# Head sums of key-value products moved to the matrix engine, in an attention and feed-forward layer

### What does this kernel compute?

```python
x = x + layernorm(attn(layernorm(x)))
x = x + layernorm(ffn(layernorm(x)))
# attn, for each token by itself; 16 heads of 8 numbers, halves of 4
Q, K, V = rms(x, g1) @ Wq.T, @ Wk.T, @ Wv.T
pQ, pK = elu(Q), elu(K)
kv = einsum('bshe,bshd->bsed', pK, V) * SCALE       # 8x8, summed over the 16 heads
w  = einsum('bshe,bsed->bshd', pQ, kv)              # e < 4 gives w1, e >= 4 gives w2
attn = 0.8 * rms_per_head(w1 - lmb * w2, g2)
attn = rms(attn, g3) + attn
out  = gelu(attn @ W1.T) @ W2.T + attn
# ffn, with ternary weights of 128x512 and 512x512
h = silu(x @ w1.T * s1) * (x @ w2.T * s2)
h = gelu(h @ h1.T * t1); h = gelu(h @ h2.T * t2); y = h @ w3.T * s3
```

### What does the change do?

The sum over heads goes from DVE to PE: the products are laid out with the head outermost, and PE adds them with an identity into a PSUM bank, for both tiles of a pair at once. `w_products` reads the sum from PSUM and runs on DVE for all 8 tiles (before: 4 on POOL). For tiles 4 to 7 the products are first added in halves (`kv_halves`), and the query products of tiles 6 and 7 likewise (`w_halves`). The factor of the second query half moves from a scaled identity to the queries. The token gain (`token_gains`, `tokens`) becomes a factor made on ACT and one multiplication. The rounded weights are written by DMA instead of by ACT and DVE. The eight PSUM banks become one pool with a list of uses for each; the two projections of a gate chunk share one bank. `x` is loaded in three transfers instead of four. All lists are rewritten; PE's list has fewer `keep_clock`.

```diff
     KV = HD * HD
-    KV_RING = 2
-    MISC_BANKS = 2
-    FFN_BANKS = 3
+    KV_RING = 4
+    KV_HALVED = (4, 5, 6, 7,)
+    W_HALVED = (6, 7,)
...
         def take_kv_products(engine, compute, t):
 
             p = t // PAIR
             engine.wait_ge(elu_ready, p + 1)
             if t >= KV_RING:
-                engine.wait_ge(kv_ready, t - KV_RING + 1)
-            k_ap = qkv_sb[:, t, E:QK].rearrange("p (e h) -> p e h", h=H)[:, :, None, :].broadcast_to([PT, HD, HD, H])
-            v_ap = qkv_sb[:, t, QK:].rearrange("p (d h) -> p d h", h=H)[:, None, :, :].broadcast_to([PT, HD, HD, H])
-            compute.tensor_tensor(kv_prods[:, t % KV_RING, :].rearrange("p (e d h) -> p e d h", d=HD, e=HD),
-                                  k_ap, v_ap, ALU.mult).then_inc(kv_prods_ready[t], 1)
+                engine.wait_ge(kv_ps_ready, (t - KV_RING) // PAIR + 1)
+            k_ap = qkv_sb[:, t, E:QK].rearrange("p (h e) -> p h e", h=H)[:, :, :, None].broadcast_to([PT, H, HD, HD])
+            v_ap = qkv_sb[:, t, QK:].rearrange("p (h d) -> p h d", h=H)[:, :, None, :].broadcast_to([PT, H, HD, HD])
+            compute.tensor_tensor(kv_prods[:, t % KV_RING, :].rearrange("p (h e d) -> p h e d", d=HD, e=HD),
+                                  k_ap, v_ap, ALU.mult
+                                  ).then_inc(kv_prods_ready[t] if t in KV_HALVED else kv_pair_ready[p], 1)
...
+        def take_kv_halves(engine, compute, t):
+
+            engine.wait_ge(kv_prods_ready[t], 1)
+            half = KV * H // 2
+            first, second = kv_prods[:, t % KV_RING, 0:half], kv_prods[:, t % KV_RING, half:]
+            compute.tensor_tensor(first, first, second, ALU.add).then_inc(kv_pair_ready[t // PAIR], 1)
+
+        def take_w_halves(engine, compute, t):
+
+            engine.wait_ge(w_prods_ready, t + 1)
+            half = H * KV // 2
+            first, second = w_prods[:, t % W_RING, 0:half], w_prods[:, t % W_RING, half:]
+            compute.tensor_tensor(first, first, second, ALU.add).then_inc(w_halved[t], 1)
+
+        def take_second_queries(engine, compute, p):
+
+            engine.wait_ge(elu_ready, p + 1)
+            engine.wait_ge(lambda_ready, 1)
+            second = qkv_sb[:, pair(p), E // 2:E]
+            compute.tensor_scalar(second, second, minus_lambda, None, ALU.mult).then_inc(q_ready[p], 1)
 
         def take_w_products(engine, compute, t):
 
-            engine.wait_ge(kv_ready, t + 1)
+            engine.wait_ge(kv_ps_ready, t // PAIR + 1)
+            engine.wait_ge(q_ready[t // PAIR], 1)
             if t >= W_RING:
-                engine.wait_ge(attn_ready, t - W_RING + 1)
+                engine.wait_ge(attn_ready[(t - W_RING) // PAIR], PAIR)
             q_ap = qkv_sb[:, t, 0:E].rearrange("p (e h) -> p e h", e=HD)[:, :, :, None].broadcast_to([PT, HD, H, HD])
-            kv_ap = kv_sb[:, t, :].rearrange("p (e d) -> p e d", d=HD)[:, :, None, :].broadcast_to([PT, HD, H, HD])
+            kv_ap = kv_bank(t // PAIR)[:, t % PAIR, :].rearrange("p (e d) -> p e d", d=HD)[:, :, None, :].broadcast_to([PT, HD, H, HD])
             compute.tensor_tensor(w_prods[:, t % W_RING, :].rearrange("p (e h d) -> p e h d", e=HD, h=H),
-                                  q_ap, kv_ap, ALU.mult).then_inc(w_prods_ready[t], 1)
+                                  q_ap, kv_ap, ALU.mult).then_inc(w_prods_ready, 1)
 
         def take_heads(engine, compute, p):
...
+        def take_tokens(engine, compute, p):
+
+            engine.wait_ge(token_factor_ready, p + 1)
             engine.wait_ge(attn_2_ready[p], 1)
-            engine.wait_ge(gains_ready, 2)
-            compute.tensor_tensor(attn_2g[:, pair(p), :], attn_2[:, pair(p), :],
-                                  token_gain[:, None, :].broadcast_to([PT, PAIR, E]), ALU.mult
-                                  ).then_inc(attn_2g_ready[p], 1)
+            compute.tensor_tensor(attn_3[:, pair(p), :], attn_2[:, pair(p), :], token_factor[:, pair(p), :], ALU.mult
...
+            for n in names:
+                sp.wait_ge(w_loaded[n], 16)
+                sp.dma_start(w_hi[n][:, :].bitcast(f32), w_full[n][:, :]).then_inc(w_hi_ready[n], 16)
...
-            constants(); rstd("in", 0); rstd("in", 1); rstd("in", 2); kv_products(1); gains(); lambda_identity()
-            w_products(0); scale_w3(); scales(); centre_w23(); kv_products(3); rstd("in", 3); w_products(2)
-            kv_products(5); token_gains(0); token_rstd(0); kv_products(6); w_products(5); token_gains(1)
-            token_rstd(1); rstd("attn", 0); w_products(7); rstd("mid", 0); rstd("attn", 1); token_rstd(2)
...
+            constants(); scales(); rstd("in", 0); rstd("in", 1); rstd("in", 2); rstd("in", 3); gains()
+            second_queries(0); kv_products(5); second_queries(1); kv_halves(5); kv_products(4); kv_halves(7)
+            centre_w23(); token_rstd(0); token_rstd(1); tokens(1); token_rstd(2); w_halves(6); rstd("attn", 0)
+            rstd("attn", 1); rstd("mid", 0); rstd("mid", 1); token_rstd(3); rstd("attn", 2); low("gate", 0, 0)
...
+            def token_factors(p):
+
+                if p == 0:
+                    act.wait_ge(gains_ready, 2)
+                    act.wait_ge(small_ready, 3)
+                act.wait_ge(tok_rstd_ready, p + 1)
+                for t in tiles(p):
+                    last = nc.scalar.activation(token_factor[:, t, :], token_gain[:, :], ACT.Identity, bias=ones_col[:, 0:1],
+                                                scale=tok_rstd[:, t:t + 1])
+                last.then_inc(token_factor_ready, 1)
...
-            gain_centre(); statistics_in(0); copy_x_t(0); statistics_in(1); copy_x_t(1); statistics_in(2)
-            statistics_in(3); copy_x_t(3); elu(0); lambda_products(); kv_products(0); kv_sums(0); lambda_sum()
-            kv_sums(1); elu(1); weights_high(0); w23_sum_of(); w_products(1); kv_products(2); kv_sums(2); elu(2)
-            kv_sums(3); kv_products(4); head_sums(0); gain_heads(0); w_products(3); heads(0); kv_sums(4); elu(3)
-            kv_sums(5); flag(); tokens(0); head_sums(1); gain_heads(1); w_products(4); kv_sums(6); heads(1); w_products(6)
-            kv_products(7); tokens(1); kv_sums(7); block_residual(0); gain_heads(2); head_sums(2); w_sums(6)
-            w_sums(7); normalise_mid(0); heads(2); head_sums(3); xn2_high(0); block_residual(1); xn2_low(0)
-            gain_heads(3); token_gains(2); heads(3); tokens(2); normalise_mid(1); copy_attn_3t(2); silu(0, 0)
...
+            gain_centre(); statistics_in(0); statistics_in(1); statistics_in(2); statistics_in(3); lambda_products()
+            copy_x_t(3); copy_x_t(1); elu(0); kv_products(0); kv_products(1); elu(1); kv_products(2); kv_products(3)
+            scale_w3(); lambda_sum(); elu(2); second_queries(2); w_products(0); w_products(1); w_products(2)
+            w_products(3); elu(3); kv_halves(4); kv_products(7); second_queries(3); head_sums(0); gain_heads(0)
+            w23_sum_of(); heads(0); w_products(4); w_products(5); gain_heads(1); head_sums(1); kv_products(6)
+            heads(1); tokens(0); kv_halves(6); head_sums(2); copy_attn_3t(0); gain_heads(2); heads(2); w_products(6)
+            copy_attn_3t(1); flag(); w_products(7); w_halves(7); tokens(2); block_residual(0); block_residual(1)
+            head_sums(3); copy_attn_3t(2); normalise_mid(0); gain_heads(3); xn2_high(0); xn2_low(0); heads(3)
+            normalise_mid(1); xn2_high(1); xn2_low(1); silu(0, 0); silu(0, 1); gate(0, 0); gate(0, 1); tokens(3)
+            high("gate", 0, 1); silu(0, 2); gate(0, 2); silu(0, 3); gate(0, 3); block_residual(2); low("gate", 0, 3)
...
+            def kv_sums(p):
+
+                wait_bank_read(pe, "kv", p)
+                pe.wait_ge(kv_pair_ready[p], PAIR)
+                heads_left = H // 2 if PAIR * p in KV_HALVED else H
+                first = PAIR * p % KV_RING
+                parts = kv_prods[:, first:first + PAIR, :].rearrange("p t (h g) -> p t h g", h=H)
+                for h in range(heads_left):
+                    last = nc.tensor.matmul(kv_bank(p), ident[:, :], parts[:, :, h, :], start=(h == 0),
+                                            stop=(h == heads_left - 1))
+                last.then_inc(kv_ps_ready, 1)
+
+            def w_sums(t):
+
+                if t in FIRST_SUMS:
+                    wait_bank_read(pe, "attn", t // PAIR)
+                if t in W_HALVED:
+                    pe.wait_ge(w_halved[t], 1)
                 else:
-
...
-                pe.wait_ge(w_prods_ready[t], 1)
+                    pe.wait_ge(w_prods_ready, t + 1)
+                parts_left = HALF if t in W_HALVED else HD
                 parts = w_prods[:, t % W_RING, :].rearrange("p (e g) -> p e g", e=HD)
-                for e in range(HD):
-                    last = nc.tensor.matmul(tile_of(attn_ps, t), (ident if e < HALF else lam_ident)[:, :], parts[:, e, :],
-                                            start=(e == 0), stop=(e == HD - 1))
-                last.then_inc(attn_ready, 1)
```

(153 more changed lines are left out.)

301 lines of the change are left out of this document (131 added, 170 removed), and 11 rows, old and new, of tables (BANK_USES, FFN_USES).

### What did one profiled run look like?

One profiled execution on the slowest core, in us unless ns is written; L12 is line 12 of the kernel. 1 busy time (PEld: TensorE's weight loads), 2 busy tenths in 40 slices (PEclk: granted clock), 3 DMA queues, 4 the chain that ended last, 5 costly groups with the idle time before them and its releaser, 6 DMA issues.

```text
span 123.2 us, 2015 instructions; the slowest of 8 cores (120.1 to 123.2 us)
## 1 busy us (share of the span) xinstructions
PE 96.3 (78%) x706; PEld 88.8 (72%) x706; DVE 83.0 (67%) x162; ACT 67.3 (55%) x181; POOL 67.2 (55%) x90
## 2 busy tenths in 40 slices
PE   5966299789608937964778989799999999999900
PEld 5942276769508936953667879799999999999900
DVE  0072299969999999979998997879945972100110
ACT  1225307997077216516689788688577533644320
POOL 4044069989996891587447658446643614521020
PEclk9999959999975699999999999999999999999995
DMA  1669971000000000000000000000000100100101
GB/s 62 121 146 320 274 264 72 6 0 0 0 0 3 0 3 0 5 0 3 0 0 0 0 5 0 0 0 0 5 0 0 43 5 5 43 0 0 48 0 48
DMA packets 3452, 4.56 MB, mean 37 GB/s; under 512 B 368, under 2 KB 2160, under 8 KB 3440
## 3 DMA queue, kind: packets, MB, share of 16 engines
q1 hardware_dynamic: 2864, 3.88, 10.4%
q10 hardware_dynamic: 576, 0.52, 1.8%
HBM read 3.88 MB, written 0.52 MB: 36 GB/s over the span
## 4 chain that ended last, share of the span: by engine, by line
PE 32%; DVE 10%; ACT 3%; POOL 3%; issue 3%; POOLq 1%; DVEq 0%; ACTq 0%
PE ffn_ps L965 7%; PE ffn_ps L963 7%; PE misc_ps L985 6%; PE qkv_ps L965 4%; PE qkv_ps L963 4%; DVE xn L774 2%; DVE attn_ps L729 2%; PE ffn_ps L939 2%; PE qkv_ps L939 1%; ACT attn_sq L574 1%; POOL arg_mid L404 1%; DVE gate_act L794 1%; POOL rstd_mid L410 1%; DVE gate_act L787 1%; PE misc_ps L845 1%
## 5 line engine op out<-in xcount | busy, mean ns | idle before, releaser
L841 PE MATMUL ffn_ps<-ident 128*128 128x128 f32 x138 | 20.3, 300 | 2.2 <-POOL ident L373 1.5
L841 PEld LDWEIGHTS ffn_ps<-ident 128*128 128x128 f32 x138 | 19.1, 214 | 3.1 <-POOL ident L373 1.5
L302 POOL TENSOR_TENSOR kv_prods<-qkv_sb 128x1024 f32<-128x1024 f32 x4 | 11.4, 2847 | 3.9 <-DVE qkv_sb L695 3.9
L610 ACT ACTIVATE h_act<-ffn_ps,columns_sb 128x256 f32<-128x256 f32 x21 | 9.9, 473 | 6.1 <-PE ffn_ps L965 6.0
L963 PE MATMUL ffn_ps<-gate_act_hi,h_hi 128*128 128x256 f32 x44 | 11.8, 295 | 0.0
L884 PE MATMUL attn_ps<-w_prods,ident 128*128 128x128 f32 x48 | 8.0, 321 | 4.5 <-DVE attn_u L743 4.5
L334 POOL TENSOR_TENSOR gate_act_lo<-gate_act,gate_act_hi 128x256 fp32r<-128x256 f32 x10 | 7.5, 754 | 7.0 <-ACT gate_act_hi L598 3.8
L334 POOL TENSOR_TENSOR h_act_lo<-h_act,h_act_hi 128x256 fp32r<-128x256 f32 x11 | 8.1, 741 | 5.8 <-DVE h_act_hi L799 4.1
L884 PEld LDWEIGHTS attn_ps<-w_prods,ident 128*128 128x128 f32 x48 | 7.4, 234 | 5.3 <-DVE attn_u L743 4.7
L965 PE MATMUL ffn_ps<-gate_act_lo,h_hi 128*128 128x256 f32 x44 | 11.2, 283 | 0.0
L963 PE MATMUL ffn_ps<-h_act_hi,h_hi 128*128 128x256 f32 x40 | 10.2, 284 | 0.0
(11 more groups left out here) (128 smaller groups left out, 303.3 us busy)
## 6 DMA issues: line engine op xcount, KB each, us to landing
h_full<-in_h_t SPq DMA_DIRECT2D x2, 1024.0 KB, 15.9
xs<-in_x ACTq DMA_DIRECT2D x4, 128.0 KB, 7.9
f_full<-in_f_t SPq DMA_DIRECT2D x1, 512.0 KB, 14.1
out<-x SPq DMA_DIRECT2D x4, 128.0 KB, 1.8
w_sb<-in_w SPq DMA_DIRECT2D x1, 320.0 KB, 12.0
wqk_sb<-in_wqk SPq DMA_DIRECT2D x1, 256.0 KB, 4.1
rows_sb<-in_rows SPq DMA_DIRECT2D x1, 134.0 KB, 8.8
columns_sb<-in_columns SPq DMA_DIRECT2D x1, 8.5 KB, 5.1
```

The costliest lines, as they stand in the source:

```text
L302: compute.tensor_tensor(kv_prods[:, t % KV_RING, :].rearrange("p (e d h) -> p e d h", d=HD, e=HD), k_ap, v_ap, ALU.mult).then_inc(kv_prods ...
L610: nc.scalar.activation(act_full[name][:, p % 2, j, :], ffn_bank(name, p, j), ACT.Gelu, scale=scale[:, j:j + 1]).then_inc(full_ready[name], 1)
L841: nc.tensor.matmul(ffn_ps[:, FFN_BANKS - 1, 0:PT], ident[:, :], ident[:, :], start=True, stop=True)
```

### How long did it take before?

| what | before |
|---|---|
| time, median of 3 runs (lowest to highest) | 124.87 us (123.95 to 126.98) |
| time of the profiled execution | 124.99 us |
| span of its slowest core (all cores) | 123.2 us (120.1 to 123.2) |
| PE, PEld busy | 96.3 us (78%), 88.8 us (72%) |
| DVE busy | 83.0 us (67%) |
| ACT, POOL busy | 67.3 us (55%), 67.2 us (55%) |
| mean granted TensorE clock of the slowest core | 0.948 |

### What was expected?

VectorE was taken to bound the attention stage and TensorE the end. Some 8 us less VectorE work and 2 to 4 us less stretch, with 1 to 3 us given back, made about 9 us: 116 us, between 110 and 124.

### What happened to the run time?

The changed kernel takes 108.56 us (median of 4 runs, 107.07 to 109.2); the kernel before, run beside it, 124.41 us (123.95 to 126.98). By these medians it is 15.9 us less. The profiled execution took 107.07 us, with a span of 105.1 us on its slowest core (102.3 to 105.1) and a mean granted clock of 0.991 on that core.

A forecast was written before the change was run, and what follows sets the result against it.

The forecast's parts named there:

- The bound: Attention stage: VectorE is the full engine, 5.00 of 5 us; from about 80 us TensorE sets the end.
- the term for the stretch beside GpSimd: VectorE products taking 2.83 us in one place, 1.22 in another: if sharing with GpSimd causes it, 2 to 4 us saved.
- The term for work: VectorE: sums and most token gains leave, six products and about 3 us of small work arrive; net some 8 us less.
- the token gains' 6.0 us: VectorE: most of the token gains leave, 6.0 us, of which some 1.5 us return as whole-pair multiplications.
- TensorE's 56 added sums: TensorE, attention stage: 56 more sums of two records each, about 13 us, fitting its idle half only at full clock.
- the way to the other side: TensorE's clock falls to 0.53, its sums take twice as long and become the path; about 129 us; slower had 0.12.
- Pair 3's attention: Pair 3's attention moves into the feed-forward stage and gives 1 to 3 us of the gain back.
- the forecast of 9 us: Whole kernel: the terms sum to a feed-forward start about 9 us earlier, nearly all of it kept at the end.

### Why was the prediction wrong?

- **The bound was named rightly, but "full" was read as "working".** The prediction took VectorE's 5.00 busy us of 5 in the attention stage as work. In 51 us of that stage about 12 were waits inside instructions, for GpSimd to finish reading. A busy row does not show them; the same instruction at two durations (2.83 and 1.22 us) does.
- **The step that failed: the term for the stretch beside GpSimd, "2 to 4 us more".** It was the main term. With GpSimd's eight products cut to a sixteenth in the kernel before, and VectorE's work untouched, the time fell by 9.8 us; with those products replaced by fills that last about as long but read nothing, by 8.6 us. In the other direction, the changed kernel with one operand of the query products put back into SBUF lost 8.0 us, and with five products put back on GpSimd 8.0 us too. This is the main cause of the outcome: VectorE's two-operand instructions and GpSimd's products no longer hold each other up, because six of the eight products left GpSimd and the two that remain lie beside instructions that read one operand from PSUM.
- **The term for work, a net of "some 8 us less" on VectorE, was counted at full price.** With its largest part, the head sums, cut in the kernel before, 8.4 us of VectorE's work, the time fell by 2.4 us; on top of the cut on GpSimd by 1.1, within the noise. Alone, the engine that fills is GpSimd (4.92 of 5 us). Part of the term was double counting too: 3.25 of the token gains' 6.0 us were already such a wait, in one place. And the term leaves out the rounding of the weights, which leaves VectorE as well: 2.45 us, of which 1.76 were a wait beside GpSimd.
- **TensorE's 56 added sums, 13 us, that "fit into its idle half only at full clock": right about the clock, not about the idle half.** With the projections ahead of them the sums made TensorE the chain from 13 to 37 us, 5.00 of 5 us busy, and its clock stayed at 1.00 from 25 to 50 us. So of the way to the other side one half came, the sums as the path, and the other did not, a clock of 0.53 that doubles them. The danger was real: where TensorE was made to wait for VectorE, by the five added products on GpSimd, its clock fell to 0.50 and the first head sums took 10.24 us in place of 7.38.
- **Pair 3's attention, which moves into the feed-forward stage and "gives 1 to 3 us back": the stage did not get longer but shorter.** From the first feed-forward product to the last, it takes 49.9 us in place of 53.0. All kernels with the old lists stay at 53.0 to 53.7 and all with the new ones at 49.9 to 51.2, so these 3 us belong to the new order, banks or fewer idle products. The traces show 1.9 of them: `keep_clock` fills 0.85 us of the stage before and none after, and TensorE is idle for 1.5 us of it before and 0.4 after. Which edit ended the idle time was not tried.

The sum: on the slowest core the attention stage is 13.0 us shorter. In the old lists it got 10.3 us shorter with GpSimd's products cut alone, 8.5 with the fills, and 11.8 with the head sums cut as well. The feed-forward stage gave 3.1 us. Against the forecast of 9 us, the stretch and the feed-forward stage were counted too low and the work, as far as the old lists show it, too high, so the errors partly cancel. What moving the head sums is worth by itself was not run in the new lists. That it mattered by giving VectorE room for four more query products and by leaving their operand in PSUM is argued from the trace; that the place of the operand matters is shown, at 8.0 us.

### What carries over to other kernels?

Before an engine's busy time is called work, compare the durations of one instruction across the trace: on VectorE a product of one shape at 1.2 and at 2.8 us is a wait that no idle column shows. Work handed from a full VectorE to GpSimd can cost about as much as it relieves: the eight products would take VectorE 9.8 us (8 times 1.22), and on GpSimd they cost the kernel 8.6 to 9.8 us. An operand left in PSUM ended the wait without removing any work. A single input in SBUF is no safe sign: beside GpSimd's products a reduction kept its 1.22 us, but a cast took 2.45 in place of 0.68. A wait ahead of TensorE should be priced with the clock that it loses.

### What did the hardware show unexpectedly?

- Size does not protect: an instruction of one number took 1.05 us in place of 0.15 because a product on GpSimd was under way.
- A short instruction can pay a whole product, and the next one again: two instructions of 0.61 us together took 3.86 us. The first ended 0.15 us after one product on GpSimd, the second 0.14 us after the next product.
- The price in the kernel (8.0 us) was above the sum of the largest stretches (4.5 us on the query products with an SBUF operand; 3.4 us on the first two key-value products with GpSimd's added ones). Part of the rest is TensorE's granted clock, which fell behind them to 0.78 and 0.50: 1.1 us on 16 records of head sums in the first case, 2.9 us on the first 64 in the second.
